# Pass one of a selective-scan and deformable-convolution network: squares in thirds, 8-bit comparisons, six product buffers, all sums over states in column groups

### Which function is being tuned?

```python
# B, C, H, W = 32, 96, 48, 48;  L = 2304;  K, N = 2, 16 (directions, states)
x_conv = silu(dwconv(norm(x) @ in_proj))
sim = <x / |x|, centre / |centre|>            # one number for each of the L pixels
sort_idx = argsort(-sim);  inv_idx = argsort(sort_idx)
xseq = x_conv[:, sort_idx]                    # pixels put in order (scatter)
for k in two directions:                      # scan of L steps, N states a channel
    hst = exp(dt * A) * hst + (dt * x) * B
    y   = sum over states of hst * C
y = (y_forward + y_backward)[:, inv_idx]      # put back (gather)
out_mamba = (y - mean) / sqrt(var + 1e-5) * gamma + beta
lc = dwconv(x_conv)                           # local branch, batch norm over all images
...                                           # gate, projection, feed-forward
...                                           # then the deformable convolution, feed-forward
```

### What does the change do?

The gathered rows are squared in three parts by ScalarE, which now also sums them (`accum_out`), where one ScalarE operation squared all and VectorE reduced; each third has a semaphore of its own for its gathers. The squares have a small tile of their own in place of the comparison tile. Comparisons are written as 8-bit floats, tie masks have six buffers in place of two, product buffers are six in place of five, and all rounds sum over states in column groups (`TOGETHER_FROM = 0`). Steps are moved: comparisons two earlier, ties three earlier, the norm of the next image two earlier, its convolution in four parts in place of three, the first step sizes and inputs two earlier, and the chain behind each step size one step longer.

```diff
-HC = 5
-TOGETHER_FROM = 4
+HC = 6
+TOGETHER_FROM = 0
...
-E_NORM = 17
+E_SQUARE = (13, 16, 19)
+E_NORM = 20
 E_BACK = (23, 24, 25)
...
-O_CMP = 19
+O_CMP = 17
+O_TIE = O_CMP - 1
+TIES = 6
...
-NORM = 40
+NORM = 38
 CONV = NORM + 6
-DT_AT = (2, 14, 26, 36, 45, 61)
-BC_AT = (3, 16, 27, 38, 51, 63)
+CONV_TAPS = (0, 3, 5, 7, TAPS)
+CPARTS = len(CONV_TAPS) - 1
+DT_AT = (0, 14, 26, 36, 45, 61)
+BC_AT = (1, 16, 27, 38, 51, 63)
...
-        rows=b("rows", [P, NT, C]), unit=b("unit", [P, NT, C]), cmp=b("cmp", [P, 2, L], BF16),
-        tie=b("tie", [P, 2, P], BF16), same=b("same", [P, P]), one=b("one", [P, 1], BF16), work=low("work", [3, CH]), local=b("local_c", [C, 2, CH]),
+        rows=b("rows", [P, NT, C]), unit=b("unit", [P, NT, C]), cmp=b("cmp", [P, 2, L], FP8),
+        tie=b("tie", [P, TIES, P], BF16), same=b("same", [P, P]), one=b("one", [P, 1], BF16),
+        one8=b("one8", [P, 1], FP8), e_squares=b("e_squares", [P, NT // NSC, C], BF16), work=low("work", [3, CH]), local=b("local_c", [C, 2, CH]),
...
-    spread_at = {max(DT_AT[q - 1] + 5, ROUND * (q - 1) + 1): q for q in rounds}
+    spread_at = {max(DT_AT[q - 1] + 6, ROUND * (q - 1) + 1): q for q in rounds}
...
-                c, part = sub_chunk(s, CONV, 3)
+                c, part = sub_chunk(s, CONV, CPARTS)
...
-                    for t in range(3 * part, 3 * part + 3):
+                    for t in range(CONV_TAPS[part], CONV_TAPS[part + 1]):
...
-                    m = pe.matmul(ps[:, BS, t:t + 1], M["tie"][:, t % 2, :], M["one"][:], start=(t == 0),
+                    m = pe.matmul(ps[:, BS, t:t + 1], M["tie"][:, t % TIES, :], M["one"][:], start=(t == 0),
                                   stop=(t == NT - 1), skip_group_check=True)
                     for b in range(t + 1, NT):
-                        m = pe.matmul(ps[:, BS, b:b + 1], M["cmp"][:, t % 2, b * P:(b + 1) * P], M["one"][:],
+                        m = pe.matmul(ps[:, BS, b:b + 1], M["cmp"][:, t % 2, b * P:(b + 1) * P], M["one8"][:],
...
+                if s in E_SQUARE:
+                    i = E_SQUARE.index(s)
+                    act.wait_ge(S[f"e_gather{i}"], (lap[0] + 1) * each_gather)
+                    if past("e_sq") + i:
+                        act.wait_ge(S["e_sq"], past("e_sq") + i)
+                    for t in range(TPS * i, TPS * (i + 1)):
+                        m = act.activation(M["e_squares"][:, t % TPS, :], ended[:, t, :], ACT.Square,
+                                           accum_out=M["var_y"][:, t:t + 1])
+                    m.then_inc(S["e_sq"], 1)
                 n = s - E_NORM
                 if n == 0:
-                    act.wait_ge(S["e_gather"], past("e_gather") + 16 * NT)
-                    if lap[0]:
-                        act.wait_ge(S["o_ranked"], past("o_ranked"))
-                    act.activation(e_squares, ended[:], ACT.Square).then_inc(S["e_sq"], 1)
-                if n == 2:
-                    act.wait_ge(S["e_var"], past("e_var") + 1)
+                    act.wait_ge(S["e_sq"], past("e_sq") + NSC)
...
-                if 4 <= n < 4 + NSC:
+                if 2 <= n < 2 + NSC:
...
-                if s - 2 in dt_at:
-                    logarithm(dt_at[s - 2])
+                if s - 3 in dt_at:
+                    logarithm(dt_at[s - 3])
...
-                        if E:
-                            dve.wait_ge(S["e_var"], past("e_var") + 1)
...
                     dve.tensor_scalar(M["cmp"][:, t % 2, t * P:L], sim[:, t * P:L], dist[:, t:t + 1],
                                       float(t * P - L), ALU.is_ge, ALU.add,
-                                      accum_out=M["not_after"][:, t:t + 1]).then_inc(S["o_cmp"], 1)
+                                      accum_out=M["not_after"][:, t:t + 1], saturate=False).then_inc(S["o_cmp"], 1)
...
                 if n == 1:
-                    dve.wait_ge(S["e_sq"], past("e_sq") + 1)
-                    dve.tensor_reduce(var_y[:], e_squares, AX.X, ALU.add).then_inc(S["e_var"], 1)
-                if n == 3:
                     dve.wait_ge(S["e_root"], past("e_root") + 1)
...
-                if s - 1 in dt_at:
-                    rounding(dt_at[s - 1])
+                if s - 2 in dt_at:
+                    rounding(dt_at[s - 2])
...
-                t, _ = sub_chunk(s, O_CMP, 1, NT)
+                t, _ = sub_chunk(s, O_TIE, 1, NT)
...
-                    if t >= 2:
-                        pool.wait_ge(S["o_ranked"], past("o_ranked") + t - 1)
+                    if t >= TIES:
+                        pool.wait_ge(S["o_ranked"], past("o_ranked") + t - TIES + 1)
...
-                if s - 3 in dt_at:
-                    softplus(dt_at[s - 3])
                 if s - 4 in dt_at:
-                    step_sizes(dt_at[s - 4])
+                    softplus(dt_at[s - 4])
                 if s - 5 in dt_at:
-                    step_inputs(dt_at[s - 5])
+                    step_sizes(dt_at[s - 5])
+                if s - 6 in dt_at:
+                    step_inputs(dt_at[s - 6])
```

More of the change, by code:

```diff
@@ L272, in build_program @@
                      "s_added", "s_y", "s_yturned", "s_yrows", "s_ystored",
-                     "e_gather", "e_sq", "e_var", "e_root", "e_inv", "e_norm", "e_back", "e_out", "e_saved0", "e_saved1")
-            dma = [S["o_scatter"], S["e_gather"]]
+                     *[f"e_gather{i}" for i in range(NSC)], "e_sq", "e_root", "e_inv", "e_norm", "e_back", "e_out", "e_saved0", "e_saved1")
+            dma = [S["o_scatter"], *[S[f"e_gather{i}"] for i in range(NSC)]]
             own = [s for s in S.values() if s not in dma]
@@ L282, in build_program @@
             with ExitStack() as ctx:
-                F = sems(top, "f_border", "f_rest")
+                F = sems(top, "f_border", "f_rest", "f_one")
                 with nc.Block() as block:
@@ L299, in _ @@
                         dve.memset(M["xpad"][:, 1:PH - 1, 0:PW:PW - 1], 0.0)
-                        dve.memset(M["one"][:], 1.0)
+                        dve.memset(M["one"][:], 1.0).then_inc(F["f_one"], 1)
+                        dve.wait_ge(F["f_one"], 1)
+                        dve.tensor_copy(M["one8"][:], M["one"][:], saturate=False)
                 nc.all_engine_barrier()
@@ L507, in pass_one @@
     ordered = sim[:, 0:NT * C].rearrange("p (t c) -> p t c", c=C)
-    e_squares = M["cmp"][:].rearrange("p a l -> p (a l)").bitcast(F32)[:, 0:NT * C].rearrange("p (t c) -> p t c", c=C)
     x_squares = sim[0:C, :]
@@ L513, in pass_one, with gathered @@
     dtr, dxr, crep, decay, h, hc = (M[n] for n in ("dtr", "dxr", "crep", "decay", "h", "hc"))
+    each_gather = 16 * NT // NSC
+    def gathered(eng, laps_done):
+        for i in range(NSC):
+            eng.wait_ge(S[f"e_gather{i}"], laps_done * each_gather)
     chunk = lambda c: slice(c * CH, (c + 1) * CH)
@@ L553, in pass_one @@
                           "o_sim", "o_lconv", "o_local", "o_stats", "o_rows", "o_square"], NCH)
-    each.update(dict.fromkeys(["o_products", "o_len", "o_inv", "o_dist", "e_sq", "e_var", "e_root", "e_inv"], 1))
+    each.update(dict.fromkeys(["o_products", "o_len", "o_inv", "o_dist", "e_root", "e_inv"], 1))
     each.update(dict.fromkeys(["o_cmp", "o_tie", "o_same", "o_ranked"], NT))
-    each.update(dict.fromkeys(["s_turned", "s_xs", "e_norm", "e_back", "e_out"], NSC))
+    each.update(dict.fromkeys(["s_turned", "s_xs", "e_sq", "e_norm", "e_back", "e_out"], NSC))
     each.update(dict.fromkeys(["s_breps", "s_scanned", "s_weighted", "s_added"], STEPS))
@@ L559, in pass_one @@
     each.update(o_rank=len(O_PARTS), n_x=16, s_rows=16, s_ystored=16 * len(backs), s_y=Q, s_dtx=R, s_relu=R, s_r1=R,
-                o_stored=16 * NCH, o_scatter=16 * NT, e_gather=16 * NT, e_saved0=32, e_saved1=16)
+                o_stored=16 * NCH, o_scatter=16 * NT, e_saved0=32, e_saved1=16)
     def past(name):
@@ L650, in store_rows @@
                 if E and i == 1:
-                    sp.wait_ge(S["e_gather"], past("e_gather") + 16 * NT)
+                    gathered(sp, lap[0] + 1)
                 tiles = slice(TPS * c, TPS * (c + 1))
@@ L814, in normalise @@
                                       start=(t == 0), stop=(t == TAPS - 1))
-                    if part == 2:
+                    if part == CPARTS - 1:
                         m.then_inc(S["n_conv"], 1)
@@ L1019, in normalise @@
                     act.activation(newton, inv, ACT.Square).then_inc(S["n_inv"], 1)
-                c, part = sub_chunk(s, CONV, 3)
-                if c is not None and part == 2:
+                c, part = sub_chunk(s, CONV, CPARTS)
+                if c is not None and part == CPARTS - 1:
                     act.wait_ge(S["n_conv"], past("n_conv") + c + 1)
@@ L1075, in end @@
                     act.activation(M["sq_y"][:], M["inv_y"][:], ACT.Square).then_inc(S["e_root"], 1)
-                if 4 <= n < 4 + NSC:
+                if 2 <= n < 2 + NSC:
                     act.wait_ge(S["e_inv"], past("e_inv") + 1)
```

(12 more changed lines are left out.)

### What did one profiled run look like?

The page is one execution under the profiler, slowest core; times in us unless marked ns, Lnnn a source line. Parts: engine busy times, 40 slices in busy tenths (PEclk is TensorE's granted clock), DMA queues, the critical chain, the costliest instruction groups (busy, mean ns, idle before and its releaser), DMA issues. The chain is left out here.

```text
span 17210.4 us, 187064 instructions
## 1 busy us (share of the span) xinstructions
PE 12779.1 (74%) x52714; PEld 6263.8 (36%) x53295; DVE 14102.6 (82%) x18932; ACT 8883.4 (52%) x16476; POOL 12373.9 (72%) x10756
## 2 busy tenths in 40 slices
PE   6777777777777777787777636777777777777776
PEld 3333333333333333343333313333333333333333
DVE  4778888888887888888888756888888888899888
ACT  3655655556555565555655434444444444444443
POOL 3777777777777777777777645777777777777776
PEclk9989999999999999999999867888888888888887
DMA  2333333333333333333333335666666666666665
GB/s 53 97 96 97 99 98 102 97 97 100 98 100 96 96 97 102 96 101 97 96 102 96 92 91 145 185 185 186 186 188 187 184 186 187 185 186 187 186 183 155
DMA packets 1297950, 2235.15 MB, mean 130 GB/s; under 512 B 713341, under 2 KB 759125, under 8 KB 1284629
## 3 DMA queue, kind: packets, MB, share of 16 engines
q1 hardware_dynamic: 896022, 1090.20, 24.4%
q0 software_dynamic: 368640, 1076.24, 21.9%
q10 hardware_dynamic: 32256, 56.64, 1.1%
HBM read 1493.27 MB, written 275.76 MB: 103 GB/s over the span
## 5 line engine op out<-in xcount | busy, mean ns | idle before, releaser
L1608 POOL DMA_INDIRECT G<-corners,idx x5184 | 4963.4, 957 | 2040.8 <-issue 1545.3
L1368 POOL TENSOR_TENSOR hc<-h,crep 128x768 f32<-128x768 f32 x2304 | 4178.4, 1815 | 2256.2 <-DVE h L1165 1092.7
L1149 DVE TENSOR_TENSOR ps<-dxr,ps 128x768 f32<-128x768 f32 x2304 | 2191.4, 951 | 1287.5 <-PE ps L752 1155.4
L1165 DVE TENSOR_TENSOR_SCAN h<-decay,carry,ps 128x768 f32<-128x768 f32 x1536 | 2775.8, 1807 | 91.4 <-ACT decay L986 38.2
L763 PE MATMUL ps<-hc,sel 128*96 128x512 f32 (+1 forms) x6144 | 2434.3, 521 | 468.3 <-POOL hc L1368 358.4
L986 ACT ACTIVATE decay<-dtr,a_neg 128x768 f32<-128x768 f32 x2304 | 2121.6, 927 | 517.0 <-DVE h L1165 498.9
L1897 DVE TENSOR_TENSOR G<-G,ps 128x1152 f32<-128x1152 f32 (+1 forms) x1152 | 1724.9, 1497 | 0.0
L752 PE MATMUL ps<-bq,pick 128*128 128x256 bf16 (+1 forms) x4027 | 1087.9, 344 | 808.3 <-DVE h L1165 512.6
L763 PEld LDWEIGHTS ps<-hc,sel 128*96 128x96 f32 x6144 | 975.8, 174 | 1675.0 <-issue 1060.7
L883 PE MATMUL ps<-xcp,w_local 128*96 128x384 f32 x3456 | 1450.0, 541 | 128.6 <-ACT local_c L1054 128.6
L1639 PE MATMUL ps<-cols_t,w_def 128*96 128x384 f32 x3456 | 1366.9, 557 | 178.0 <-ACT prow L1827 172.1
(11 more groups left out here) (235 smaller groups left out, 23876.4 us busy)
## 6 DMA issues: line engine op xcount, KB each, us to landing
crep<-c_rows SPq DMA_DIRECT2D x3072, 96.0 KB
dtr<-rel SPq DMA_DIRECT2D x2304, 96.0 KB, 2.1
dxr<-one_e SPq DMA_DIRECT2D x2304, 96.0 KB
corners<-prow SPq DMA_DIRECT2D x1536, 72.0 KB
G<-corners,idx POOLq DMA_INDIRECT x5184
x_in<-in_x SPq DMA_DIRECT2D x32, 864.0 KB, 6.4
local_all<-local_c ACTq DMA_DIRECT2D x192, 144.0 KB
sim<-sorted_rows SPq DMA_DIRECT2D x32, 864.0 KB, 6.8
```

Of the source, the lines that this page charges most:

```text
L1149: dve.tensor_tensor(drive, dxr[:, q % 2, cg, :], drive, ALU.mult).then_inc(S["s_drive"], 1)
L1165: dve.tensor_tensor_scan(along(h[:, v % HR, :], k), along(decay[:, v % 3, :], k), along(wide(bank_of("step", v % STEPS), P), k), first, AL ...
L1368: pool.tensor_tensor(hc[:, v % HC, :], h[:, v % HR, :], crep[:, g % CRING, :], ALU.mult).then_inc(S["s_weighted"], 1)
L1608: pool.indirect_dma_start(M["G"][:, slot(g), k, :], None, table(r), bass.IndirectOffsetOnAxis(M["idx"][side(r)][:, t, k:k + 1], 0)).then_i ...
```

### How fast was the old version?

| | |
|---|---|
| time, median of 3 runs | 17215.82 us (17192.74 to 17233.56) |
| the profiled execution's own time | 17212.17 us |
| its span | 17210.4 us |
| VectorE (DVE) busy | 14102.6 us, 82% |
| TensorE (PE) busy | 12779.1 us, 74% |
| GpSimd (POOL) busy | 12373.9 us, 72% |
| ScalarE (ACT) busy | 8883.4 us, 52% |
| mean granted TensorE clock | 0.866 of full speed |

### What was expected?

VectorE's in-order recurrence waits on whichever engine is late, none saturated. Per lap 8.3 + 2 + 6 - 4 = 12 us, times 32 images 380 us, less for the ramp: 16,850 us, between 16,600 and 17,120.

### Faster or slower?

Run time went up by 1.4%.

The changed kernel takes 17448.1 us (median of 6 runs, 17431.49 to 17471.91), the kernel before 17195.76 us (median of 6, 17182.67 to 17233.56). The ratio is 1.0144, with a 95% interval of 1.0131 to 1.0157.

What follows compares the result with a forecast made beforehand.

Steps and rivals of the forecast that it cites:

- VectorE loses a wait of 6.35 us for the squares and a reduction of 1.95 us, with 4 us given back to GpSimd: net 4 us: Pass one, VectorE: moving the squares to ScalarE saves 8.3 us a lap; perhaps 4 us returns as waits for GpSimd.
- The wait for the spread inputs shortens by 2 us since the chain starts two steps earlier: Pass one, VectorE: the 3.87 us wait for spread step inputs loses some 2 us a lap through the earlier chain.
- The strongest way to the other side: Later rounds' inputs leave a step later, sums wait for three products: 2 to 3 us waits, about 17,300 us; slower 0.06.
- TensorE saves 24 us a lap, a quarter of which counts: Pass one, sums over states: column groups save 0.5 us in each of 48 steps; 6 us a lap counts.
- 8-bit comparisons count as nothing: Comparisons written in 8 bits: durations stay as they are, so no gain was counted.

### Why was the prediction wrong?

**The cause.** In pass one a lap, one image's worth of work, has 72 steps of VectorE's recurrence, 4.3 us each on average. Six times a lap a chain of operations computes step sizes and step inputs, and 24 transfers then spread the results over 128 partitions. The change made each chain one step longer while the next chain's place stayed. The transfers then start one step later, and ScalarE, which may not overwrite their source before they land, waits for them in order, with its other work behind it. With that one step taken back and all else as changed, the kernel took 16888.0 us (ratio to before 0.9825) in place of 17448.1 us (1.0144): 560 us, more than twice the loss of 252.

**The forecast.** It was 16,850 us, between 16,600 and 17,120, from a sum of 12 us gained a lap. Measured: 7.3 us lost a lap, 19 us away. With the chains' length and start as before and all the rest of the change, the lap was 300.5 us, against 308.6 before and 315.9 with the change. So the rest gained 8.1 us where the sum had 10, and the new schedule of the chains lost 15.4 us where the sum had 2 gained. Its steps:

- *VectorE loses a wait of 6.35 us for the squares and a reduction of 1.95 us, with 4 us given back to GpSimd: net 4 us.* The two are gone from the trace after. Of the 8.1 us, the grouped sums by themselves gave 1.2 (a lap of 307.4 us). About 7 us are left for squares, moved steps and buffers together; these were not run one by one, and the 4 us given back were not measured apart. This part was not too high.
- *The wait for the spread inputs shortens by 2 us since the chain starts two steps earlier.* **This step failed.** Before the change VectorE waited there 3.87 us. The chain starts two steps earlier, but being a step longer it hands over its result only one step earlier. The place named did gain: the time from the recurrence of step 11 to that of step 12 fell from 6.5 to 4.4 us. But the chain was looked at only from the side of who reads its result. Its buffers have a second user, the transfers of the round before. The last spread of a lap now leaves at step 67 and the next chain wants the buffers at step 72, 5 steps later, where it was 8 (66 to 74): the time from one recurrence to the next, summed over steps 0 and 1, went from 6.7 to 14.0 us. In the middle of the lap the gap is smaller still: chains start at steps 36 and 45, and the spread between them leaves at 42 and no longer at 41, so 3 steps are left of 4; between those at 26 and 36 it is 4 of 5. From first issue to a free buffer the traces show 16.8 us, 15.2 of it the issue of 24 transfers by one queue. At step 45 that time went from 9.2 to 16.7 us, at steps 34 and 35 from 7.9 to 12.0.
- *The strongest way to the other side* named the right part, spread inputs that leave a step later, but put the waits of 2 to 3 us at the start of each round, at the reader, and gave a slower kernel 6 in 100. The stall is at the writer and bigger: 11.85 us of ScalarE's time in one lap at step 45, with VectorE idle for 4.07 and 8.41 us behind it.
- *TensorE saves 24 us a lap, a quarter of which counts.* The 24 us came from a misreading: the busy time of the sums was divided by 1536 matmuls of each width as if each were a step, but the 16 laps hold 768 such steps, two matmuls of each width in a step. By the same rows a step costs 1.73 us in the ordinary form and 0.72 in column groups. With the grouped sums alone, the sums took 799.7 us in place of 1467.3 us in the same 5000 us of pass one, some 41 us less a lap. TensorE's whole busy time fell by less, 3906.5 to 3668.5 us, as the other matmuls got longer (local convolution 540 to 594 ns) and some records are missing before. Next to nothing of it counted: that kernel's ratio is 0.9993 (0.9983 to 1.0002), its lap 1.2 us shorter in place of 6. VectorE's waits for the replicated B stayed, 563.2 us before and 590.8 us in that run. TensorE's granted clock fell from 0.92 to 0.83 there; whether the gain would have come at the old clock was not separated. By the Trainium skill, TensorE: Matmul & The Clock Gate, Part 1 (What's actually happening), the array is held at half rate unless it has been busy lately. The trace agrees with that in direction, with 0.92 at 3906.5 us busy and 0.83 at 3668.5 us. The Trainium skill, same page, Part 3 (Measured speedup vs the span model), has a measured speedup of 2.38 for three column tiles. The rows of the kernel before agree, 1.73 against 0.72 us, a factor of 2.4.
- *8-bit comparisons count as nothing.* Right: the largest takes 2597 ns on VectorE, against 2607 before.

**The clock was the tempting story.** After the change it is 0.82 in pass one where it was 0.92. With the sums of rounds 0 to 3 made step by step again in the changed kernel it returned to 0.91, and the time stayed at 17448.27 us. That shows that the grouped sums, with less work and a lower clock, are not the loss; what the clock costs by itself it does not show.

**Early start and chain length act together.** Starting the first chain two steps earlier gained 90 us with the short chain (16977.61 to 16888.0, ratios 0.9874 and 0.9825) and lost 95 us with the long one (17352.81 to 17448.1, ratios 1.0094 and 1.0144). With the short chain it costs 2.8 us a lap at steps 0 and 1 and gives 3.2 at step 11, with the long one it costs 7.5 and gives 4.7. Step 2 gives another 3.1 and 2.8 us; with the long chain other steps take some back, step 14 above all (4.3 to 6.9 us).

**What the longer chain was good for.** In the kernel before, VectorE waited for ScalarE's part of the chain once a lap, 74.4 us in 16 laps. With the long chain that wait is gone, but ScalarE's wait for the transfers rose from 94.3 us in the same stretch to 231.4 us, and at step 45 it is ScalarE that holds back VectorE and TensorE.

### What carries over to other kernels?

When a chain in a static schedule is made longer or moved, check both ends: who reads its result, and when the next turn of the chain wants its buffers back. Count the time of the transfers that read those buffers from their first issue: 24 of 96 KB from one queue held them for 16.8 us here, nearly four steps of this schedule, and the change left three. Look also at what stands in order behind the engine that would wait. Work taken off an engine that is not last at the place in question is worth nothing until a run shows it. And when a group's busy time is turned into a cost per step, count how many instructions of the group a step has.

### What did the runs show of the hardware?

- Around step 45, before and after, SyncE's queue took 7.51 to 7.53 and 7.58 to 7.61 us to issue 12 transfers of 96 KB each, 0.63 us apiece; elsewhere in a lap some sets of 12 took 8.6 us. The last landing followed the last issue by no more than 1.6 us (16.8 - 15.2), so most of the time for which the source buffer is held is that of the issues. Whether the queue itself or the DMA engines, busy for 0.59 and 0.70 of these two sets in the trace before, set their pace is not shown. The Trainium skill, DMA: Bandwidth & Descriptors, Rules for kernel authors, says that spreading DMAs over issuing engines saves only the sequencer's issue time. No run here split these issues.
- In this kernel TensorE's granted clock fell by a tenth (0.92 to 0.83 in the mean) when work was taken off it, and came back (0.82 to 0.91) when the work was put back, with no change in time either way.
